# Identity matmuls by TensorE ahead of units before which the planner sees it idle, in a one-core kernel of two transformer layers

## The chip, the core and the metric

One core of a Trainium2 chip. The metric is the device time of one execution in microseconds; lower is better. The engines are TensorE (PE: matrix products and transposes into PSUM), VectorE (DVE), ScalarE (ACT), GpSimd (POOL) and SyncE (SP, which issues transfers). They run side by side and wait for each other by semaphores.

## What is computed

Two layers, one after the other, on `x` of 4 batches x 512 rows x 256 channels, both modulated by a vector per batch. The first is a gated linear recurrence with ternary weights and rounded activations, the second an attention block with 16 heads. Cut to what matters:

```
mod = chain of five bitlinear layers on silu(c)            # small, ahead of all batches
mx  = layernorm(x) * (1 + sc) + sh
i, f, g = bitlinear(mx, wi), sigmoid(bitlinear(mx, wf)), bitlinear(mx, wg)
h   = scan over rows of  f * h + silu(i) * (1 - f)
x   = x + g_msa * bitlinear(rmsnorm(h) * silu(g), wo)
x   = x + g_mlp * bitlinear(silu(gate) * y, wm2),  gate, y = bitlinear(mlp_in, wm1)
q, k, v = layernorm(x), modulated, @ qkv_w.T + qkv_b
x   = x + gate * (softmax(q k.T / 4 + mask) v @ proj_w.T + b)
x   = x + gate * (gelu(h @ fc1_w.T + b) @ fc2_w.T + b)
bitlinear(x, w): x is rms-normed, scaled by its row's largest absolute value, rounded; w is -1, 0 or 1 times its mean
```

## The kernel before

The first 80 to 95 us are a prologue: weights are loaded, made ternary, and the modulation is computed. Then the four batches go through the same steps, in pairs that share two slots of memory. A step is named by its batch and a short name. For one batch, in order: `zf`, `zi`, `zg` turn the rounded inputs of three ternary products (PE transposes by the identity `ident`; ACT reads the bank and takes the rounding constant off); `pf`, `pi`, `pg` are the products; `tf` and `td` turn the gate and the input of the recurrence, which DVE scans; `o` turns its result back; `w` and `pw` are the output projection; `m`, `G`, `Y` the first half of the ternary feed-forward part; `ty`, `pm` its second half; `xt`, `k`, `q`, `v` begin the attention. There `A` are scores of which DVE takes the row maxima (two banks each), `B` the scores less their maximum (ACT takes the exponential), `PV` the weighted sums, `a`, `pa`, `n`, `fc1`, `fc2` the rest.

PSUM has eight banks of 128 x 512 fp32. A function at import time, `plan`, simulates the five engines with a table of durations, gives every PE result its bank, and fixes the order in which each engine meets the steps (`woven` replays it). Planned times play no other part: on the chip only semaphores hold an engine. Planned time begins at 0 behind the prologue, with all engines free.

`BEFORE[unit]` are the units that had the bank ahead of a unit; `free` makes PE wait until they have been read. PE's program for a unit is: wait for the data (for `turned`, a count on a semaphore of DVE or ACT), wait for the bank, then the matmuls, of which the last signals `bank_full`. Just ahead of the first unit, `zf` of batch 0, PE waits for three row copies and for the parameters (lines 1490 and 1491):

```
        pe.wait_ge(row_copied, 3)
        pe.wait_ge(par_ready, 3)
```

The third copy is the last of ACT's line 1168. Lines that matter below: on PE 1488 (spread of rows, the last of the prologue), 1506 (`turned`), 1523 (products), 1566 (`o`), 1583 (`G`, `Y`), 1593 (`ty`), 1622 (`A`), 1648 (`B`), 1665 (`PV`); on ACT 1168 (row copies), 1226 (reads `zf`, `zi`, `zg`, `w`, `m`), 1235 (gates from `pf`, `pi`, `pg`), 1252 (reads `tf`); on DVE 1930 and 2108 (largest absolute values), 1947 (rounding), 1971, 2034 and 2056 (factors), 2019 (input of the scan), 2024 (scan), 2075 (reads `ty`); on POOL 1084 and 1091 (`z_i`, `z_g`, factors of a batch's inputs), 1100 (`gsg`, factor of the gate).

Of the kernel before, what the change touches and what calls it, by code (L numbers as in the profile page):

```python
# [20 lines left out]
P = 128  # L21
BATCH, SEQ, DIM = 4, 512, 256
# [368 lines left out]
    sp("gates_in", 0.5, late=5.0)  # L391


BANK, BEFORE, FULL, TAKEN, WHEN = {}, {}, {}, {}, {}


def plan():
# [73 lines left out]
    while left:  # L471
        moved = False
        for engine in engines:
            if clear[engine] > now + 1e-6:
                continue
            best = None
            for c in of_engine[engine]:
                key = head[c]
                if key is None or best and best[0] <= -level[key] or not ready(c, engine, key):
                    continue  # L480
                name, rank = key[1], -level[key]
                if engine == "PE" and unit_of(key):
                    name = unit_of(key)[1]
                    if name not in SAME and not rooms(name, now):
                        continue
                    if name in HELD and held[name] >= HELD[name] or name == "B" and (group or closing):
                        continue
                if engine == "ACT" and name in TABLE:
                    if group and (key[0] != group[0] or name not in group[1]):
                        continue  # L490
                    if not group and key[1:] in OPENS and held["B"]:
                        closing = True
                        continue
                if (engine == "POOL" or name in SHARED_PORT) and port > now + 1e-6:
                    continue
                best = rank, c, key
            if best is None:
                continue
            _, c, key = best
            _, took, late, _ = STEPS[key]  # L500
            name = key[1]
            if engine == "PE" and now < SLOW_UNTIL:
                took *= SLOW
            if engine == "ACT" and name in TABLE:
                if table != TABLE[name]:
                    took += TABLE_LOAD
                    table = TABLE[name]
                if key[1:] in OPENS:
                    group = key[0], GROUPS[key[1:]], OPENS[key[1:]]
                    closing = False  # L510
                if group and key[1:] == group[2]:
                    group = None
            end = now + took
            if engine == "POOL" or name in SHARED_PORT:
                port = end
            unit = unit_of(key) if engine == "PE" else None
            if unit:
                if unit[1] in SAME:
                    bank, width = BANK[key[0], SAME[unit[1]], key[2]], 1
                else:  # L520
                    bank, width = min(rooms(unit[1], now))[1], 1 + (unit[1] in WIDE)
                BANK[unit] = bank
                BEFORE[unit] = [owner_of[b] for b in range(bank, bank + width) if owner_of[b]]
                for b in range(bank, bank + width):
                    owner[b] = owner_of[b] = unit
                order[bank] += 1
                fulls[bank] += unit[1] != "O"
                TAKEN[unit], FULL[unit] = order[bank], fulls[bank]
                if unit[1] in HELD:
                    held[unit[1]] += 1  # L530
            unit = (key[0], name[:-1], *key[2:])
            if name.endswith("_") and unit in BANK:
                if unit[1] not in SAME.values():
                    for b in range(8):
                        if owner[b] == unit:
                            owner[b], bank_free[b] = None, end + late + SIGNAL
                events.append(end + late + SIGNAL)
                if unit[1] in HELD:
                    held[unit[1]] -= 1
            if late.__class__ is tuple:  # L540
                pipe = max(pipe, end) + late[1]
                late = pipe + late[2] - end
            WHEN[key] = now
            done[key] = (end, end + late + SIGNAL)
            clear[engine] = end
            events += [end, end + late + SIGNAL]
            place[c] += 1
            head[c] = CHAINS[c][1][place[c]] if place[c] < len(CHAINS[c][1]) else None
            ready_at[c] = None
            left -= 1  # L550
            moved = True
        if not moved:
            later = [t for t in events if t > now + 1e-6]
            assert later, [(e, CHAINS[c][1][place[c]]) for e in engines for c in of_engine[e] if place[c] < len(CHAINS[c][1])]
            now = min(later)
            events = later
# [29 lines left out]
def build(nc, d):  # L586
# [798 lines left out]
    def _(pe):  # L1385
# [107 lines left out]
        def free(*unit):  # L1493

            for before in BEFORE[unit]:
                taken(pe, *before)

        def turned(i, name, src, ready, count):

            for c in range(CT):  # L1500
                yield i, name, c
                if c == 0:
                    pe.wait_ge(ready, count)
                free(i, name, c)
                for t in range(TT):
                    last = nc.tensor.transpose(bank_of(i, name, c)[:, t * P:(t + 1) * P], src[:, t, c * P:(c + 1) * P], ident[:])  # L1506
                last.then_inc(bank_full[BANK[i, name, c]], 1)

        def by_token(i, name, xT, w, kts, *before, tern=0, wide=0):

            for a in range(CT):
                yield i, name, a
                if i < 2 and tern:
                    pe.wait_ge(tern_in, tern)
                if i < 2 and wide:
                    pe.wait_ge(tern_wide, wide)
                if a == 0:
                    for unit in before:
                        taken(pe, i, *unit)
                free(i, name, a)  # L1520
                for t in (2 * a, 2 * a + 1):
                    for k in range(kts):
                        last = nc.tensor.matmul(bank_of(i, name, a)[:, (t % 2) * DIM:(t % 2 + 1) * DIM], xT[:, k, t * P:(t + 1) * P],  # L1523
                                                w[:, k, :], start=k == 0, stop=k == kts - 1)
                last.then_inc(bank_full[BANK[i, name, a]], 1)

        def by_channel(i, name, n, w, xT, *before, ready=None, count=0):

            yield i, name, n
            if i < 1 and ready is not None:  # L1530
                pe.wait_ge(ready, count)
            for unit in before:
                taken(pe, i, *unit)
            free(i, name, n)
            for k in range(CT):
                last = nc.tensor.matmul(bank_of(i, name, n), w[:, k, n * P:(n + 1) * P], xT[:, k, :], start=k == 0, stop=k == CT - 1)  # L1536
            last.then_inc(bank_full[BANK[i, name, n]], 1)
# [17 lines left out]
        def mixer(i):  # L1555
            s, r = i % 2, i // 2
            yield from turned(i, "td", z3[s][:, 1], d1_ready[s], r + 1)
            for a in range(CT):
                yield i, "o", a
                if a == 0:  # L1560
                    taken(pe, i, "td", 0)
                    taken(pe, i, "td", 1)
                free(i, "o", a)
                for t in (2 * a, 2 * a + 1):
                    for c in range(CT):
                        last = nc.tensor.transpose(bank_of(i, "o", a)[:, (t % 2) * DIM + c * P:(t % 2) * DIM + (c + 1) * P],
# [5 lines left out]
            for t in range(TT):  # L1572
                for name, at in (("G", 0), ("Y", HID)):
                    for h in range(2):
                        yield i, name, t, h
                        taken(pe, i, "m", 1)
                        if i >= 2:
                            taken(pe, i - 2, "fc2", 1)
                        else:
                            pe.wait_ge(tern_wide, 5)  # L1580
                        free(i, name, t, h)
                        for c in range(CT):
                            last = nc.tensor.matmul(bank_of(i, name, t, h), xq[s][:, 0, c, t * P:(t + 1) * P],  # L1583
                                                    tern["wm1"][:, c, at + h * 512:at + (h + 1) * 512], start=c == 0, stop=c == CT - 1)
                        last.then_inc(bank_full[BANK[i, name, t, h]], 1)
            for k in range(KH):
                yield i, "ty", k
                if k == 0:
                    pe.wait_ge(yq_ready[s], r * 2 + 2)
                    pe.wait_ge(yqa_ready[s], r * 2 + 2)  # L1590
                free(i, "ty", k)
                for t in range(TT):
                    last = nc.tensor.transpose(bank_of(i, "ty", k)[:, t * P:(t + 1) * P], sgate[s][t][:, k * P:(k + 1) * P], ident[:])  # L1593
                last.then_inc(bank_full[BANK[i, "ty", k]], 1)
# [17 lines left out]
        def scores_for_max():  # L1612
            for i in range(BATCH):
                s, r = i % 2, i // 2
                for k in range(NA):
                    yield i, "A", k
                    if k % (NA // CT) == 0:
                        pe.wait_ge(stacks_in[i % 2][k // (NA // CT)], (i // 2 + 1) * STACKS)
                    free(i, "A", k)
                    for n in (2 * k, 2 * k + 1):  # L1620
                        h, t = n // PER * HPG + n % HPG, n // HPG % TT
                        last = nc.tensor.matmul(banks_of(i, "A", k)[:, n % 2], QS[s][0:A_ROWS, h, t * P:(t + 1) * P], KS[s][0:A_ROWS, h, :],  # L1622
# [3 lines left out]
        def turn_maxes():  # L1626
            for i in range(BATCH):
                s, r = i % 2, i // 2
                for g in range(HG):
                    yield i, "tm", g  # L1630
                    pe.wait_ge(nm_ready[s], r * HG + g + 1)
                    free(i, "tm", g)
                    for t in range(TT):
                        last = nc.tensor.transpose(bank_of(i, "tm", g).bitcast(BF16)[0:2 * HPG, t * P:(t + 1) * P],
                                                   nmb[:, s * HG + g, t].rearrange("p s j -> p (s j)"), identb[:])
# [33 lines left out]
        def turn_outputs():  # L1669
            for i in range(BATCH):  # L1670
                for g in range(HG):
                    yield i, "ot", g
                    taken(pe, i, "O", g)
                    free(i, "ot", g)
                    for t in range(TT):
                        last = nc.tensor.transpose(bank_of(i, "ot", g)[:, t * P:(t + 1) * P], oT[i % 2][:, g % 2, t * P:(t + 1) * P], ident[:])
                    last.then_inc(bank_full[BANK[i, "ot", g]], 1)
# [544 lines left out]
```

## Time and profile before

| | us |
|---|---|
| median of 3 runs (700.88 to 707.98) | 705.54 |
| the profiled execution | 706.7 |
| its span, first to last instruction | 704.9 |
| PE busy / DVE busy / ACT busy / POOL busy | 561.5 / 488.6 / 420.4 / 140.2 |
| weight loads (PEld, beside PE) | 313.7 |
| mean granted clock of PE, share of full | 0.921 |

Busy time is the union of an engine's instructions. PE runs at the clock that it is granted, at one of two levels, 1.2 and 2.4 GHz; a table of stretches shows which one as a share of the full one. In an engine's order of time a bracket says how long it was idle ahead of a row, and what ended that.

### The profile page before, as it was taken

Reading aid. Unit: us, or ns where it says so; the run is one execution under the profiler, and the core shown is the slowest. Engines: PE = TensorE matmul, PEld = TensorE weight load, DVE = VectorE, ACT = ScalarE, POOL = GpSimd, SP = SyncE. Lnnn points to the kernel's source line nnn. Section 1 sums busy time; section 2 is a strip of 40 time slices with the busy share of each in tenths; the row PEclk is TensorE's granted clock in tenths of the full one; section 3 lists DMA queues with packets and bytes.
Section 4 is the critical chain, followed back from the end, with each engine's and each line's share of the span. In section 5 each row is a group of like instructions: output and inputs, shape, how many; then the busy total and the mean of one; then the engine's idle time right before and its main releaser. Section 6 shows DMA issues by size and latency. Waiting matters only on the chain.

```text
span 704.9 us, 9559 instructions
## 1 busy us (share of the span) xinstructions
PE 561.5 (80%) x3116; PEld 313.7 (45%) x3127; DVE 488.6 (69%) x933; ACT 420.4 (60%) x797; POOL 140.2 (20%) x152
## 2 busy tenths in 40 slices
PE   0127925573569699997998799979989999999996
PEld 0127824342535223455572343836534342245575
DVE  1656777869886877679799957597798688751102
ACT  4689497286265076786336878843486656875410
POOL 1103044135161020113012324121132000010200
PEclk9999966596699879998999999989989999999999
DMA  7986630000004402430002013310100341000001
GB/s 287 418 304 240 225 114 0 2 0 0 1 2 138 136 0 66 143 115 0 1 1 89 3 50 96 125 54 1 60 1 2 103 138 35 2 1 0 1 1 60
DMA packets 26042, 53.17 MB, mean 75 GB/s; under 512 B 3825, under 2 KB 20213, under 8 KB 24073
## 3 DMA queue, kind: packets, MB, share of 16 engines
q1 hardware_dynamic: 25976, 52.53, 21.9%
q8 instruction: 26, 0.43, 0.2%
q14 instruction: 24, 0.19, 0.1%
q10 hardware_dynamic: 16, 0.02, 0.0%
HBM read 43.97 MB, written 8.45 MB: 74 GB/s over the span
## 4 chain that ended last, share of the span: by engine, by line
PE 51%; DVE 20%; issue 14%; ACT 5%; DVEq 4%; POOL 3%; POOLq 1%; ACTq 1%; DMA 1%
PE ps L1536 11%; PE ps L1665 7%; PE ps L1648 7%; DVE negm L2126 6%; PE ps L1696 6%; PE ps L1622 5%; PE ps L1523 5%; PE ps L1506 3%; PE ps L1593 2%; DVE arena L2092 2%; DVE amax L2108 1%; DVE xx L1927 1%; DVE arena L1947 1%; POOLq L1039 1%; DVEq L1710 1%
## 5 line engine op out<-in xcount | busy, mean ns | idle before, releaser
L2126 DVE TENSOR_REDUCE negm<-ps 128x2 f32<-128x1024 f32 x128 | 150.5, 1216 | 23.3 <-PE ps L1622 22.9
L1356 ACT ACTIVATE arena<-ps 128x512 f32<-128x512 f32 x256 | 135.1, 608 | 40.7 <-PE ps L1648 39.2
L1506 PE MATMUL ps<-ident,arena 128*128 128x128 f32 x320 | 52.3, 314 | 45.4 <-DVE arena L1947 38.6
L1622 PE MATMUL ps<-arena 97*128 97x512 bf16 x256 | 77.6, 398 | 12.7 <-DVE negm L2126 10.3
L1648 PE MATMUL ps<-arena 99*128 99x512 bf16 x256 | 81.1, 399 | 3.5 <-DVE arena L2092 1.4
L1665 PE MATMUL ps<-arena 128*32 128x512 f32 x512 | 70.4, 621 | 0.5 <-ACT arena L1356 0.2
L1506 PEld LDWEIGHTS ps<-ident,arena 128*128 128x128 f32 x320 | 42.7, 161 | 59.0 <-DVE arena L1947 30.5
L1536 PE MATMUL ps<-arena,w_fc 128*128 128x512 f32 x128 | 58.6, 605 | 0.0
L1696 PE MATMUL ps<-w_fc,arena 128*128 128x256 f32 x256 | 57.0, 380 | 0.1
L2155 DVE TENSOR_TENSOR arena<-ps,gates 128x512 f32<-128x512 f32 x16 | 11.1, 691 | 63.4 <-PE ps L1696 44.4
L1648 PEld LDWEIGHTS ps<-arena 99*128 99x128 bf16 x256 | 22.8, 100 | 68.4 <-issue 36.3
L1696 PEld LDWEIGHTS ps<-w_fc,arena 128*128 128x128 f32 x256 | 48.3, 190 | 8.0 <-issue 1.1
L1622 PEld LDWEIGHTS ps<-arena 97*128 97x128 bf16 x256 | 21.7, 99 | 56.8 <-DVE negm L2126 26.7
L1377 ACT ACTIVATE arena<-ps,cols 128x512 f32<-128x512 f32 x32 | 22.0, 687 | 37.7 <-PE ps L1536 37.7
L1163 ACT ACTIVATE xx<-arena 128x2048 bf16<-128x2048 f32 (+4 forms) x25 | 34.4, 1378 | 15.0 <-DMA arena<-in_wa 15.0
L1226 ACT ACTIVATE arena<-ps 128x512 bf16<-128x512 f32 x40 | 21.7, 595 | 31.5 <-PE ps L1506 31.5
L1523 PE MATMUL ps<-tern_all,arena 128*128 128x256 bf16 x256 | 34.1, 290 | 4.6 <-ACT arena L1226 2.7
L1536 PEld LDWEIGHTS ps<-arena,w_fc 128*128 128x128 f32 x128 | 24.6, 196 | 27.3 <-issue 26.4
L1116 POOL TENSOR_TENSOR arena<-arena,rows 128x1024 f32<-128x1024 f32 x12 | 28.1, 2359 | 35.1 <-DVE arena L2092 35.0
L1583 PE MATMUL ps<-tern_all,arena 128*128 128x512 bf16 x124 | 29.8, 378 | 5.5 <-ACT arena L1226 1.9
L1536 PE MATMUL ps<-arena,w_qkv 128*128 128x512 f32 x64 | 32.0, 627 | 2.3 <-ACT arena L1242 2.1
L1523 PEld LDWEIGHTS ps<-tern_all,arena 128*128 128x128 bf16 x256 | 26.0, 104 | 11.9 <-issue 7.6
(193 smaller groups left out, 953.4 us busy)
## 6 DMA issues: line engine op xcount, KB each, us to landing
arena<-in_wa SPq DMA_DIRECT2D x4, 2304.0 KB, 23.5
arena<-kparts_scratch SPq DMA_DIRECT2D x48, 128.0 KB
arena<-qparts_scratch SPq DMA_DIRECT2D x48, 128.0 KB
kparts_scratch<-arena SPq DMA_DIRECT2D x24, 128.0 KB, 2.2
qparts_scratch<-arena SPq DMA_DIRECT2D x24, 128.0 KB, 2.3
arena<-mod_scratch SPq DMA_DIRECT2D x6, 384.0 KB, 3.9
arena<-in_wm SPq DMA_DIRECT2D x1, 2048.0 KB, 9.9
xx<-in_x SPq DMA_DIRECT2D x4, 512.0 KB, 5.1
```

Source lines behind the costliest of these rows:

```text
L1116: nc.gpsimd.tensor_tensor(sgate[s][t], y[s][:, t], rows[:, ROWS["nm2"][0]:ROWS["nm2"][1]], ALU.mult).then_inc(yn_ready[s], 1)
L1163: nc.scalar.activation(absjunk[:, c % 2, 0:e - a], flat[:, a:e], ACT.Abs, accum_out=asum[:, c:c + 1]).then_inc(abs_done, 1)
L1356: nc.scalar.activation(PR[s][:, n % 2, j, :], bank_of(i, "B", e), ACT.Exp).then_inc(bank_taken[BANK[i, "B", e]], 1)
L1506: last = nc.tensor.transpose(bank_of(i, name, c)[:, t * P:(t + 1) * P], src[:, t, c * P:(c + 1) * P], ident[:])
L1523: last = nc.tensor.matmul(bank_of(i, name, a)[:, (t % 2) * DIM:(t % 2 + 1) * DIM], xT[:, k, t * P:(t + 1) * P], w[:, k, :], start=k == 0, ...
L1536: last = nc.tensor.matmul(bank_of(i, name, n), w[:, k, n * P:(n + 1) * P], xT[:, k, :], start=k == 0, stop=k == CT - 1)
L1583: last = nc.tensor.matmul(bank_of(i, name, t, h), xq[s][:, 0, c, t * P:(t + 1) * P], tern["wm1"][:, c, at + h * 512:at + (h + 1) * 512], s ...
L1622: last = nc.tensor.matmul(banks_of(i, "A", k)[:, n % 2], QS[s][0:A_ROWS, h, t * P:(t + 1) * P], KS[s][0:A_ROWS, h, :], start=True, stop=True)
L1648: nc.tensor.matmul(bank_of(i, "B", e), KS[s][0:B_ROWS, h, kt * P:(kt + 1) * P], QS[s][0:B_ROWS, h, :], start=True, stop=True).then_inc(ban ...
L1665: last = nc.tensor.matmul(bank_of(i, "O", g)[32 * j:32 * j + 32], V[s][:, kt, g * HPG + j, :], PR[s][:, n % 2, j, :], start=kt == 0, stop= ...
L1696: last = nc.tensor.matmul(bank_of(i, "fc2", a)[:, (t % 2) * DIM:(t % 2 + 1) * DIM], gelu[s][:, k, t * P:(t + 1) * P], w_fc2[:, k, :], star ...
L2126: nc.vector.tensor_reduce(negm[:, s * HG + g, t, j:j + 2], banks_of(i, "A", k), AX.X, ALU.max, negate=True).then_inc(bank_taken[BANK[i, "A ...
```

## The change

`plan` also notes for each PE unit how long PE and the unit's bank have both been free, in planned time, when the unit begins: `IDLE`. `free` then issues, behind its waits for the bank, a number of matmuls that follows from it. Each multiplies the bf16 identity `identb` (128 x 128) by itself, repeated four times to 512 columns, into the bank of the unit that comes next; the unit's own matmuls begin with `start=True` and overwrite it. In each unit's program `free` now stands ahead of the wait for the data, where it stood behind it.

```
+MARGIN, WINDOW = 0.8, 3.4
+
+
+def fillers(idle):
+
+    cold = min(idle - MARGIN, WINDOW)
+    return int(cold / 0.43 + max(0.0, idle - MARGIN - WINDOW) / 0.25) if cold > 0.8 else 0
...
                 BANK[unit] = bank
+                IDLE[unit] = now - max(clear["PE"], *bank_free[bank:bank + width])
...
             for before in BEFORE[unit]:
                 taken(pe, *before)
+            for _ in range(fillers(IDLE[unit])):
+                nc.tensor.matmul(bank_of(*unit), identb[:], bcast(identb[:], 1, SEQ // P), start=True, stop=True)
...
             for c in range(CT):
                 yield i, name, c
+                free(i, name, c)
                 if c == 0:
                     pe.wait_ge(ready, count)
-                free(i, name, c)
```

The same swap of lines stands in `by_token`, `by_channel`, `mixer`, `scores_for_max`, `turn_maxes` and `turn_outputs`. Of the planner's 760 units nine have planned idle time enough for a matmul: `zf` of batch 0 (20.72 us planned, 73 matmuls), `td` (2.46, 3), `o` (2.34, 3), `w` (10.34, 32), `zi` of batch 1 (2.85, 4), `m` of batch 0 (4.18, 7), `w` of batch 1 (8.25, 24), `ty` of batch 0 (7.66, 21), and the third `A` of batch 2 (1.70, 2): 169 in all.

PE's order from the end of the prologue to `w` of batch 0, before (128x128 with `ident` are transposes of `zf`, `zi`, `zg`, then after the products `tf` and `td`, `o` (line 1566) and `w`):

```order
L1483 MATMUL ps<-ident,mod1T 4x128 x4
L1488 MATMUL ps<-ident,nmT_room 4x128 x12
L1506 MATMUL ps<-ident,arena 128x128 x24
L1523 MATMUL ps<-tern_all,arena 128x256 x24
L1506 MATMUL ps<-ident,arena 128x128 x16
L1566 MATMUL ps<-ident,arena 128x128 x8
L1506 MATMUL ps<-ident,arena 128x128 x8
```

The same place in the changed kernel (its lines are numbered 10 to 12 higher; 1508 is the new matmul):

```order
L1493 MATMUL ps<-ident,mod1T 4x128 x4
L1498 MATMUL ps<-ident,nmT_room 4x128 x12
L1508 MATMUL ps<-identb 128x512 x73
L1518 MATMUL ps<-ident,arena 128x128 x24
L1535 MATMUL ps<-tern_all,arena 128x256 x24
L1518 MATMUL ps<-ident,arena 128x128 x8
L1508 MATMUL ps<-identb 128x512 x3
L1518 MATMUL ps<-ident,arena 128x128 x8
L1508 MATMUL ps<-identb 128x512 x3
L1578 MATMUL ps<-ident,arena 128x128 x8
L1508 MATMUL ps<-identb 128x512 x32
L1518 MATMUL ps<-ident,arena 128x128 x8
```

Nothing has changed places; 73, 3, 3 and 32 matmuls stand between. Further on PE's order around `w` of batch 1 (behind the last `G` and `Y` of batch 0, line 1583) and `ty` of batch 0 (line 1593), before:

```order
L1566 MATMUL ps<-ident,arena 128x128 x8
L1583 MATMUL ps<-tern_all,arena 128x512 x6
L1506 MATMUL ps<-ident,arena 128x128 x8
L1523 MATMUL ps<-tern_all,arena 128x256 x8
L1593 MATMUL ps<-ident,arena 128x128 x32
L1523 MATMUL ps<-tern_all,arena 128x256 x32
```

And in the changed kernel:

```order
L1578 MATMUL ps<-ident,arena 128x128 x8
L1595 MATMUL ps<-tern_all,arena 128x512 x6
L1508 MATMUL ps<-identb 128x512 x24
L1518 MATMUL ps<-ident,arena 128x128 x8
L1535 MATMUL ps<-tern_all,arena 128x256 x8
L1508 MATMUL ps<-identb 128x512 x21
L1605 MATMUL ps<-ident,arena 128x128 x32
L1535 MATMUL ps<-tern_all,arena 128x256 x32
```

Here 24 and 21 matmuls stand between, ahead of `w` and ahead of `ty`. The other engines' orders are as before.

## Rows read from the trace of the kernel before

**Rows 1.** The page's slices: granted clock of PE, in tenths, 40 equal slices

```profile
PEclk9999966596699879998999999989989999999999
```

**Rows 2.** Stretches: us, then busy PE, PEld, DVE, ACT, POOL, clock, DMA, GB/s

```profile
91.90:101.00 9.10, 0.04 (x1) 0.07 (x2) 7.00 (x12) 7.97 (x10) 5.69 (x5) 0.50 0.26 76
101.00:108.90 7.90, 7.10 (x32) 5.82 (x33) 7.18 (x23) 7.77 (x14) 0.00 (x0) 0.50 0.42 167
...
115.80:143.00 27.20, 13.60 (x58) 10.32 (x59) 22.21 (x53) 9.17 (x28) 10.38 (x12) 0.50 0.00 2
...
163.60:187.40 23.80, 8.75 (x39) 7.51 (x40) 20.45 (x44) 8.64 (x24) 5.24 (x10) 0.50 0.00 1
187.50:211.30 23.80, 15.53 (x92) 9.16 (x92) 21.33 (x47) 12.57 (x23) 13.05 (x11) 1.00 0.00 1
```

**Rows 3.** The same table, the last stretch to the end

```profile
420.00:704.90 284.90, 268.86 (x1320) 139.50 (x1323) 171.80 (x284) 161.18 (x311) 38.48 (x35) 0.97 0.14 42
```

**Rows 4.** PE in order of time: start, length, instructions, [idle ahead, releaser]

```profile
86.25 2.78 PE L1488 MATMUL ps<-ident,nmT_room 128*4 128x128 f32 x24
100.96 3.98 PE L1506 MATMUL ps<-ident,arena 128*128 128x128 f32 x16 [11.92 <-DVE arena L1947]
...
116.23 1.94 PE L1566 MATMUL ps<-ident,arena 128*128 128x128 f32 x8 [2.10 <-issue]
127.45 1.97 PE L1506 MATMUL ps<-ident,arena 128*128 128x128 f32 x8 [9.29 <-DVE arena L1947]
...
138.61 1.97 PE L1506 MATMUL ps<-ident,arena 128*128 128x128 f32 x8 [1.84 <-DVE arena L1947]
...
148.35 1.97 PE L1506 MATMUL ps<-ident,arena 128*128 128x128 f32 x16 [3.60 <-DVE arena L1947]
...
171.03 1.97 PE L1506 MATMUL ps<-ident,arena 128*128 128x128 f32 x8 [9.75 <-DVE arena L1947]
...
182.48 6.08 PE L1593 MATMUL ps<-ident,arena 128*128 128x128 f32 x32 [6.73 <-DVE arena L1947]
```

**Rows 5.** PE in order of time, places that give prices

```profile
197.09 3.40 PE L1583 MATMUL ps<-tern_all,arena 128*128 128x512 bf16 x15 [0.97 <-ACT arena L1226]
205.71 0.38 PE L1583 MATMUL ps<-tern_all,arena 128*128 128x512 bf16 x1
247.42 1.91 PE L1648 MATMUL ps<-arena 99*128 99x512 bf16 x4
400.25 3.68 PE L1593 MATMUL ps<-ident,arena 128*128 128x128 f32 x32 [1.07 <-DVE negm L2126]
409.51 1.06 PE L1665 MATMUL ps<-arena 128*32 128x512 f32 x8
```

**Rows 6.** ACT in order of time, around `zf` of batch 0

```profile
93.75 0.80 ACT L1168 ACTIVATE gates<-ps 4x768 f32<-4x768 f32 x1 [0.59 <-ACT gates L1168]
...
105.52 3.00 ACT L1226 ACTIVATE arena<-ps 128x512 bf16<-128x512 f32 x6
...
113.12 0.93 ACT L1235 ACTIVATE arena<-ps,dscale 128x256 f32<-128x256 f32 x2
```

**Rows 7.** DVE and POOL in order of time, behind ACT's gates of batch 0

```profile
111.75 1.23 DVE L2019 SCALAR_TENSOR_TENSOR arena<-arena 128x1024 f32<-128x1024 f32 x1 [1.21 <-ACT arena L1235]
114.19 2.35 POOL L1100 TENSOR_TENSOR arena<-arena,rows 128x1024 f32<-128x1024 f32 x1 [16.30 <-ACT arena L1235]
118.89 1.22 DVE L1930 TENSOR_REDUCE amax<-arena 128x4 f32<-128x1024 f32 x1 [2.76 <-POOL arena L1084]
```

**Rows 8.** DVE in order of time: its next pause, and the reads of `ty`

```profile
146.91 0.17 DVE L1937 SCALAR_TENSOR_TENSOR qscale<-ainv,rlimit 128x4 f32<-128x4 f32 x1 [1.37 <-POOL rlimit L1072]
...
186.19 0.69 DVE L2075 TENSOR_SCALAR arena<-ps 128x512 bf16<-128x512 f32 x1 [1.01 <-PE ps L1593]
187.72 0.69 DVE L2075 TENSOR_SCALAR arena<-ps 128x512 bf16<-128x512 f32 x1 [0.84 <-PE ps L1593]
188.60 0.69 DVE L2075 TENSOR_SCALAR arena<-ps 128x512 bf16<-128x512 f32 x1 [0.18 <-PE ps L1593]
```

More of the change, by code:

```diff
@@ L391, in tail_steps @@
     sp("gates_in", 0.5, late=5.0)
-BANK, BEFORE, FULL, TAKEN, WHEN = {}, {}, {}, {}, {}
+MARGIN, WINDOW = 0.8, 3.4
+def fillers(idle):
+    cold = min(idle - MARGIN, WINDOW)
+    return int(cold / 0.43 + max(0.0, idle - MARGIN - WINDOW) / 0.25) if cold > 0.8 else 0
+BANK, BEFORE, FULL, TAKEN, WHEN, IDLE = {}, {}, {}, {}, {}, {}
 def plan():
@@ L1516, in by_token @@
                     pe.wait_ge(tern_wide, wide)
+                free(i, name, a)
                 if a == 0:
@@ L1519, in by_token @@
                         taken(pe, i, *unit)
-                free(i, name, a)
                 for t in (2 * a, 2 * a + 1):
@@ L1531, in by_channel @@
                 pe.wait_ge(ready, count)
+            free(i, name, n)
             for unit in before:
                 taken(pe, i, *unit)
-            free(i, name, n)
             for k in range(CT):
@@ L1559, in mixer @@
                 yield i, "o", a
+                free(i, "o", a)
                 if a == 0:
@@ L1562, in mixer @@
                     taken(pe, i, "td", 1)
-                free(i, "o", a)
                 for t in (2 * a, 2 * a + 1):
@@ L1575, in mixer @@
                         yield i, name, t, h
+                        free(i, name, t, h)
                         taken(pe, i, "m", 1)
@@ L1580, in mixer @@
                             pe.wait_ge(tern_wide, 5)
-                        free(i, name, t, h)
                         for c in range(CT):
@@ L1587, in mixer @@
                 yield i, "ty", k
+                free(i, "ty", k)
                 if k == 0:
@@ L1590, in mixer @@
                     pe.wait_ge(yqa_ready[s], r * 2 + 2)
-                free(i, "ty", k)
                 for t in range(TT):
@@ L1616, in scores_for_max @@
                     yield i, "A", k
+                    free(i, "A", k)
                     if k % (NA // CT) == 0:
                         pe.wait_ge(stacks_in[i % 2][k // (NA // CT)], (i // 2 + 1) * STACKS)
-                    free(i, "A", k)
                     for n in (2 * k, 2 * k + 1):
@@ L1630, in turn_maxes @@
                     yield i, "tm", g
+                    free(i, "tm", g)
                     pe.wait_ge(nm_ready[s], r * HG + g + 1)
-                    free(i, "tm", g)
                     for t in range(TT):
@@ L1672, in turn_outputs @@
                     yield i, "ot", g
+                    free(i, "ot", g)
                     taken(pe, i, "O", g)
-                    free(i, "ot", g)
                     for t in range(TT):
```

## Prediction

> **What bounds the kernel now.** I read the page's slices first: the clock that TensorE (PE) is granted is not full in a part of the first third [rows 1]. The table of stretches says where. At 0.50, the lower of the two levels (1.2 of 2.4 GHz), lie 91.9 to 108.9, 115.8 to 143.0 and 163.6 to 187.4 us; PE works 7.1, 13.6 and 8.75 us in them [rows 2]. If all of that went at full clock, half of it, 14.7 us, would come back at most. Late in the kernel PE has no slack: from 420 us to the end it is busy 268.9 of 284.9 us [rows 3]. The order on each engine is fixed, so what is late when the attention begins is late at the end.
>
> Then I read PE's own order of time. The brackets are the waits that the change fills: 11.92, 2.10, 9.29, 1.84, 3.60, 9.75 and 6.73 us [rows 4]. They are not gaps of an engine with nothing to do; they are turns of a chain in which ACT, POOL and DVE quantise batches 0 and 1 between short matmul groups. In the two long cold stretches DVE is the engine without slack, busy 22.2 of 27.2 and 20.45 of 23.8 us [rows 2].
>
> **What is added.** Nothing is removed and no order changes. 169 matmuls of 512 columns stand ahead of nine units: 73 ahead of the first transpose of `zf` (batch 0), 3 ahead of `td`, 3 of `o`, 32 of `w`, 4 of batch 1's `zi`, 7 of `m`, 24 of batch 1's `w`, 21 of `ty`, 2 of an `A` of batch 2. The counts come from the planner's idle times, and they stand in PE's queue: once PE is there, all of them run, whether the data have come or not. So each place is a race between a count and a real wait.
>
> The price of one, at full clock: 15 matmuls of `G`/`Y` (bf16, 512 columns) take 3.40 us, one alone 0.38, so (3.40 - 0.38) / 14 = 0.216 us. At low clock twice that, 0.433; four of `B` there take 1.91 us, which fits [rows 5]. How long PE works before the clock rises, two places show. `ty` starts at 182.48 and works without a break, and the clock is low to 187.4 and full from 187.5: 5.0 us. `zf` starts at 100.96, and it is still low at 108.9, 8.0 us later, but PE had worked only 7.1 of those 7.9 us [rows 2, 4]. Fillers come without a break like `ty`, so I take 5.0. The ends are a rise at once, and 8.0.
>
> **The first place decides.** The planner counts 20.72 us of idle there, because its time begins at zero with PE free. On the chip PE spreads rows until 86.25 + 2.78 = 89.0 us, and then a wait that stands ahead of the fillers holds it for ACT's third row copy, which ends at 93.75 + 0.80 = 94.55 us [rows 4, 6]. So the fillers start at 94.55. `zf` could start at 100.96: there is room for 6.4 us, not for 20.7. They take 5.0 / 0.433 = 11.5 fillers at low clock and 61.5 x 0.216 = 13.3 us at full clock, 18.3 us in all, and end at 112.85. `zf` starts there, 11.9 us late. Its first bank holds four transposes; at full clock 32 take 3.68 us [rows 5], so four take about 0.6 with their tail, and ACT can read them from 113.5.
>
> Not all of the 11.9 counts. ACT read `zf` only at 105.52 before, since it had ternary weights and a rounding to do until then. ACT is 113.5 - 105.52 = 8.0 us late. From 105.52 to 114.05 its rows follow each other with no pause: six `L1226`, ten and two `L1235`, and two `L1252` [rows 6], which shows the first and the last of them. So a faster PE shortens nothing there. DVE's wait of 1.21 us and POOL's of 16.30 us are both ended by ACT's `L1235` [rows 7], and batch 1's products on POOL stand behind the one that waits. No engine has other work to put into the hole. So all are 8.0 us late. With a rise at once the fillers end at 94.55 + 15.8 = 110.3, 5.4 late; after 8.0 us, 9.5 late.
>
> **The other places are nearly free.** The 3 ahead of `td` cost 0.65 to 1.3 us while DVE makes its input for 1.23 us [rows 7]; the 3 ahead of `o` have 2.10; the 4 cost 0.9 to 1.7 in a wait of 1.84; the 7 cost 1.5 to 3.0 in 3.60. The 32, with 5.0 us at low clock, cost 5.0 + 20.5 x 0.216 = 9.4 in 9.29 and some 0.9 more, by which `o` ahead of them shrinks when it is not cold. The 24 follow dense work, 5.2 us in 9.75, and 10.4 if cold. The 21 cost 5.0 + 9.5 x 0.216 = 7.05 in 6.73 [rows 4]: `ty` is 0.3 us late; all at low clock they would be 21 x 0.433 - 6.73 = 2.4 late. The 2 of batch 2 cost 0.4 to 0.9 in a wait that I don't show; as DVE sets that part's pace, I take nothing.
>
> **What the clock gives back.** `o` of batch 0 is cold, but DVE stands behind it for POOL, 2.76 us ended by `L1084` [rows 7]: nothing. `w`, `pw`, `zf`, `pf`, `zi` and `zg` between 127 and 143 us are cold beside a DVE that has no pause until 146.91 us, and that one, 1.37 us, is ended by POOL [rows 8]: nothing, or at most a part of the 1.37. Batch 1's `w` (171.03) and the `pw` behind it lie beside DVE's other busy stretch: nothing. `ty` is the one clear gain: 32 transposes that lie mostly in the cold against 3.68 us at full clock, and DVE waits for them 1.01 + 0.84 + 0.18 = 2.0 us [rows 5, 8]. 2.0 less the 0.3 of lateness is 1.7.
>
> Sum: +8.0 - 1.7 = +6.3 us. The profiled execution took 706.7 us (its span 704.9), so it would be 713.0. It lies 1.2 above the median of the runs shown, 705.54; on that median I forecast 711.8, +0.9%.
>
> **Two rules beside the rows.** For a stream of weight loads and matmuls of 512 columns, the Trainium skill ("TensorE: Matmul & The Clock Gate", section "Back-to-back issue gap") gives about 0.131 us each. By it the 73 would end at 94.55 + 5.0 + 61.5 x 0.131 = 107.6, an estimate from that page, and ACT would be some 2.7 us late and not 8.0. The `G`/`Y` row is such a stream and is against it.
>
> The same page (section "HAM oscillation — how this bites in real kernels") counts half of the time at half clock as penalty and advises to leave no gaps. By it the fillers would be worth 14.7 us here. The 22.2 of 27.2 us of DVE are against it.
>
> **Rivals.**
> Slow rise (slower by over 1%): the clock rises after 8.0 us of fillers, as behind 100.96. The first place costs 9.5, the 21 ahead of `ty` end 2.4 late, and `ty`, cold again, gives nothing back: +11.9, 717.4 us. From a rise after 5.7 us on (8.35 + 0.7 - 2.0) the sum passes 7.05, which is 1%. For it: that one slow rise; against it: `ty`'s 5.0, which is unbroken work like the fillers. At its far end the clock never rises: 73 x 0.433 = 31.6 us, ACT 21 late, 727 or more.
> Not slower: the lateness at `zf` is caught up, and `ty`'s 2.0 us remain: 703.5. For it: ACT, not PE, held the chain until 105.52. Against it: POOL's 16.30 and DVE's 1.21 us are ended by ACT's read-out of these very banks.
> All cold work comes back on the path: 8.0 - 14.7 = -6.7, 698.8 us. For it: PE's groups are links of the chain; against it: DVE's busy stretches.
> Closer packing: fillers, which all load the same weights, pack like the 8 matmuls of `PV`, also of 512 columns, in 1.06 us [rows 5], 0.097 each after the first. The 73 end at 105.5, ACT is 0.6 late, 0.6 - 2.0: 704.1. Against it: `PV` fills only 32 columns of weights at a time, and the fillers all 128, as `G`/`Y`.
>
> **Chances.** The forecast 0.60, slow rise 0.19 (never rising within it, 0.03), not slower 0.11, all cold work back 0.05, closer packing 0.05. The forecast's own range, a rise after 3.5 to 6.5 us, is 7.25 - 2.0 to 8.75 + 1.1 - 2.0, that is 711 to 713.5; the three runs lie from 700.88 to 707.98, which blurs each case by some 2 us. 706 to 717 leaves out the quick cases and the coldest. About 1% (712.6 us here) is what a measurement of this kernel can tell from no change; it lies inside the forecast's own range. So: faster 0.04, within 1% 0.55, slower 0.41.
>
> **What would show it.** In the changed profile: 73 matmuls of the new line from about 94.6 to 113 us, with the granted clock full from about 99.5; `zf` starting near 112.9; ACT's `L1226` of batch 0 near 113.5 after a pause of some 8 us ended by PE; POOL's `gsg` near 122.2 in place of 114.19; `ty` in about 3.7 us, and DVE's 2.0 us of waits there gone. The prediction is wrong if `zf` starts well before 112 or after 115, if ACT's pause is not about 8 us, or if the DVE stretches beside the cold work get shorter.

## The result and the profile after

| | before | after |
|---|---|---|
| median of 16 runs, us | 705.27 | 711.69 |
| lowest to highest | 700.88 to 707.98 | 706.91 to 714.29 |
| ratio, 95% interval | | 1.0089, 1.0069 to 1.0110 |
| the profiled execution / its span | 706.7 / 704.9 | 711.66 / 709.8 |
| mean granted clock | 0.921 | 0.954 |

The changed kernel is 0.9% slower, at a higher clock. The page of after: busy times, then granted clock in 40 slices, beside [rows 1].

```profile
PE 594.4 (84%) x3296; PEld 323.2 (46%) x3296; DVE 490.1 (69%) x933; ACT 420.3 (59%) x797; POOL 139.8 (20%) x152
...
PEclk9999989889899959999999999999999999999999
```

PE is busy for 32.9 us more than before (561.5), which is what the new matmuls take (42.2 us on the page) less what the others save, some 9 us; DVE, ACT and POOL are busy for the same time within 1.5 us. The clock is at 0.8 or more in every slice but one, where five had 0.5 or 0.6 before.

PE in order of time in the changed kernel, from the first new matmuls to the first `A` (line 1508 is the new one; 1518 are the transposes of `zf` and its kin, 1535 the products, 1605 `ty`, 1548 `k` and `q`, 1634 `A`), beside [rows 4]:

```profile
94.19 18.22 PE L1508 MATMUL ps<-identb 128*128 128x512 bf16 x73 [5.43 <-ACT gates L1178]
112.25 2.78 PE L1518 MATMUL ps<-ident,arena 128*128 128x128 f32 x24
...
124.40 7.07 PE L1508 MATMUL ps<-identb 128*128 128x512 bf16 x32
134.69 1.09 PE L1518 MATMUL ps<-ident,arena 128*128 128x128 f32 x8 [3.22 <-DVE arena L1959]
136.62 1.87 PE L1535 MATMUL ps<-tern_all,arena 128*128 128x256 bf16 x8 [0.83 <-ACT arena L1236]
...
148.19 1.06 PE L1518 MATMUL ps<-ident,arena 128*128 128x128 f32 x8 [0.88 <-ACT arena L1272]
...
167.72 5.34 PE L1508 MATMUL ps<-identb 128*128 128x512 bf16 x24
177.59 1.97 PE L1518 MATMUL ps<-ident,arena 128*128 128x128 f32 x8 [4.53 <-DVE arena L1959]
...
182.00 5.79 PE L1508 MATMUL ps<-identb 128*128 128x512 bf16 x21
188.97 3.72 PE L1605 MATMUL ps<-ident,arena 128*128 128x128 f32 x32 [1.18 <-DVE arena L1959]
...
214.26 5.37 PE L1548 MATMUL ps<-arena,w_qkv 128*128 128x512 f32 x8 [2.02 <-ACT arena L1252]
...
236.55 1.03 PE L1634 MATMUL ps<-arena 97*128 97x512 bf16 x4
```

The 73 start when ACT's last row copy ends and occupy PE for 18.2 us; `zf` follows them with no wait at all, at 112.25 in place of 100.96. At the seven places that follow, PE still waits behind the new matmuls, for 0.17 us at batch 1's `zi` up to 4.53 us at batch 1's `w`, so there they were not too many. The two ahead of the `A` of batch 2 run behind the wait for its bank and not inside it; they make that `A` 0.4 us late, and PE waits 1.12 us right behind it. `ty` takes 3.72 us.

The other engines in the changed kernel, in order of time, beside [rows 6 to 8]: ACT's first read of `zf`, POOL's `gsg`, and on DVE the input of the scan, the wait for POOL ahead of batch 0's `m`, the four reads of `ty`, and the product with `nm1` that follows them.

```profile
112.89 3.04 ACT L1236 ACTIVATE arena<-ps 128x512 bf16<-128x512 f32 x6 [7.69 <-PE ps L1518]
121.43 2.35 POOL L1110 TENSOR_TENSOR arena<-arena,rows 128x1024 f32<-128x1024 f32 x1 [24.63 <-ACT arena L1245]
118.98 1.23 DVE L2031 SCALAR_TENSOR_TENSOR arena<-arena 128x1024 f32<-128x1024 f32 x1 [8.01 <-ACT arena L1245]
153.42 0.16 DVE L1949 SCALAR_TENSOR_TENSOR qscale<-ainv,rlimit 128x4 f32<-128x4 f32 x1 [0.65 <-POOL rlimit L1082]
190.96 2.47 DVE L2087 TENSOR_SCALAR arena<-ps 128x512 bf16<-128x512 f32 x4
193.36 1.21 DVE L2068 TENSOR_TENSOR arena<-arena,rows 128x1024 f32<-128x1024 f32 x1
```

Two rows of the kernel before that answer to the last of these and to the first `A`:

```profile
189.20 1.22 DVE L2056 TENSOR_TENSOR arena<-arena,rows 128x1024 f32<-128x1024 f32 x1
232.36 1.03 PE L1622 MATMUL ps<-arena 97*128 97x512 bf16 x4
```

The same steps, after less before, are a ladder:

| step | before | after | later by, us |
|---|---|---|---|
| ACT's third row copy ends | 94.55 | 94.14 | -0.41 |
| `zf` starts (PE) | 100.96 | 112.25 | 11.29 |
| ACT reads `zf` | 105.52 | 112.89 | 7.37 |
| `gsg` (POOL) | 114.19 | 121.43 | 7.24 |
| `w` (PE) | 127.45 | 134.69 | 7.24 |
| DVE after POOL, ahead of `m` | 146.91 | 153.42 | 6.51 |
| `ty` (PE) | 182.48 | 188.97 | 6.49 |
| DVE behind its reads of `ty` | 189.20 | 193.36 | 4.16 |
| first `A` (PE) | 232.36 | 236.55 | 4.19 |
| end of the span | 704.9 | 709.8 | 4.9 |

So the time is lost in one place, between 94 and 113 us, and comes back in two, 0.73 us ahead of `m` and 2.33 us at `ty`. Counted from the row copy, 7.65 us are lost and 4.60 are left when the attention begins. The two profiled executions lie 5.0 us apart, the medians 6.4, with an interval of 4.9 to 7.8 us (0.69% to 1.10% of 705.27).

### The profile page after: what moved, and what is told of

Its sections match the earlier page's. It is cut to its first block, busy times and chain, and to the rows that moved or that the text cites. A ratio compares the mean times of both kernels' runs of the same rounds, so it can differ in the third digit from the quotient of the medians.

```text
span 709.8 us, 9903 instructions
## 1 busy us (share of the span) xinstructions
PE 594.4 (84%) x3296; PEld 323.2 (46%) x3296; DVE 490.1 (69%) x933; ACT 420.3 (59%) x797; POOL 139.8 (20%) x152
## 4 chain that ended last, share of the span: by engine, by line
PE 52%; DVE 20%; issue 14%; DVEq 4%; ACT 4%; POOL 2%; POOLq 2%; DMA 1%; ACTq 0%
PE ps L1548 11%; PE ps L1677 7%; PE ps L1660 7%; DVE negm L2138 6%; PE ps L1708 6%; PE ps L1535 5%; PE ps L1634 5%; PE ps L1508 3%; PE ps L1518 2%; DVE arena L2104 2%; POOLq L1049 1%; DVE amax L2120 1%; DVE arena L1959 1%; PE ps L1605 1%; DVE xx L1939 1%
## 5 line engine op out<-in xcount | busy, mean ns | idle before, releaser
L1518 PE MATMUL ps<-ident,arena 128*128 128x128 f32 x320 | 45.5, 287 | 19.7 <-DVE arena L1959 13.3
L1518 PEld LDWEIGHTS ps<-ident,arena 128*128 128x128 f32 x320 | 38.0, 148 | 33.3 <-issue 14.0
L1508 PE MATMUL ps<-identb 128*128 128x512 bf16 x169 | 42.2, 409 | 6.1 <-ACT gates L1178 5.4
L1595 PE MATMUL ps<-tern_all,arena 128*128 128x512 bf16 x128 | 32.1, 395 | 3.2 <-issue 1.5
## 6 DMA issues: line engine op xcount, KB each, us to landing
arena<-in_wm SPq DMA_DIRECT2D x1, 2048.0 KB, 10.2
```

What stands on the lines that cost most here:

```text
L1508: nc.tensor.matmul(bank_of(*unit), identb[:], bcast(identb[:], 1, SEQ // P), start=True, stop=True)
```

## The experiments

Each kernel is the changed one with another count, in one case another width, in `free`; `unit` is the batch, the name and the number of what comes next. Each ratio is against the kernel before on the same chip, whose medians there were 705.68, 705.96 and 705.53 us in the three groups.

My theory was a race at each place: new matmuls cost only what runs on when the data are there and another engine waits, and they give back only what an engine waited for behind a cold group. The rivals were a tax (each of the 169 costs 6.4 / 169 = 0.038 us wherever it stands), the order (what costs is that the bank's wait now stands ahead of the data's), and, for the gains, that the next engine takes them back.

**The first place taken out.**

```
-            for _ in range(fillers(IDLE[unit])):
+            for _ in range(0 if unit == (0, 'zf', 0) else fillers(IDLE[unit])):
```

> The changed kernel without the 73 ahead of zf; the other 96 matmuls stay. Theory (the race at the first place is lost, the rest is nearly free): ACT reads zf at 105.5 as before, POOL's gsg is back near 114.2, and what the clock gave back stays: DVE's 2.0 us of waits ahead of its reads of ty are gone and some 0.7 us ahead of batch 0's m. So about 2.7 us less than the kernel before, near 702.5, ratio 0.996. Rival tax (each matmul costs wherever it stands, 6.4 us over 169): 96 of them cost 3.6 us, near 709. Rival order (the bank's wait ahead of the data's wait is what costs): near 709 to 711 too.

Measured: 702.59 us, ratio 0.9953 (0.9931 to 0.9975). 96 of the 169 together make the kernel faster, by 0.2% to 0.7%. In its profile ACT reads `zf` at 104.15 us with no pause ahead of it, `ty` takes 3.72 us, and DVE's wait ahead of batch 0's `m` is 0.63 us. The tax and the order fall.

**The first place alone.**

```
+            for _ in range(fillers(IDLE[unit]) if unit == (0, 'zf', 0) else 0):
```

> Only the 73 ahead of zf; none at the other eight places. Theory: zf starts near 112.5, ACT reads it near 113, 7.5 to 8 us late, and nothing comes back but what the clock keeps by itself: ty runs mostly cold again and DVE waits for it some 2 us. So +7.4 to +8 us, near 713, ratio 1.011. Rival tax: 73 of 169 of the 6.4 us, +2.8, near 708. Rival order: near 711.

Measured: 712.53 us, ratio 1.0111 (1.0078 to 1.0144). ACT and POOL, in order of time, and DVE's reads of `ty`:

```profile
111.11 3.05 ACT L1236 ACTIVATE arena<-ps 128x512 bf16<-128x512 f32 x6 [6.95 <-PE ps L1518]
119.64 2.35 POOL L1110 TENSOR_TENSOR arena<-arena,rows 128x1024 f32<-128x1024 f32 x1 [23.19 <-ACT arena L1245]
...
191.81 0.69 DVE L2087 TENSOR_SCALAR arena<-ps 128x512 bf16<-128x512 f32 x1 [1.01 <-PE ps L1605]
192.81 0.69 DVE L2087 TENSOR_SCALAR arena<-ps 128x512 bf16<-128x512 f32 x1 [0.31 <-PE ps L1605]
193.69 0.69 DVE L2087 TENSOR_SCALAR arena<-ps 128x512 bf16<-128x512 f32 x1 [0.18 <-PE ps L1605]
```

The whole loss is here, +7.8 us by the ratio (0.0111 x 705.68; the interval is 5.5 to 10.2), and DVE waits for `ty` again, 1.50 us in all where it was 2.03 in [rows 8]. In this execution the 73 took 17.48 us and ACT's pause was 6.95; so the lateness itself varies by some tenths with when the clock rises.

**The order alone.**

```
+            for _ in range(0):
```

> No matmul is added anywhere; only the wait for the bank stands ahead of the wait for the data. Theory: the same time as before within 1 us, near 705.3, ratio 1.000. Rival order: all or most of the 6.4 us is here.

Measured: 705.32 us, ratio 0.9992 (0.9964 to 1.0021). The turned-round waits cost nothing that can be seen.

**`ty` alone.**

```
+            for _ in range(fillers(IDLE[unit]) if unit == (0, 'ty', 0) else 0):
```

> Only the 21 ahead of ty of batch 0. Theory: ty takes about 3.7 us, the three DVE waits ahead of its reads of ty (2.0 us in all) are gone, so about 2 us less than before, near 703.3, ratio 0.997; ahead of that nothing moves, and batch 1's zg still holds ACT. Rival (DVE's or ACT's next wait takes the 2 us back by the time the attention begins): no change, A of batch 0 starts at 232.4 as before.

Measured: 703.82 us, ratio 0.9983 (0.9954 to 1.0012). PE around `ty`, DVE's reads of it, and DVE's wait ahead of `m`:

```profile
175.81 6.82 PE L1508 MATMUL ps<-identb 128*128 128x512 bf16 x21
182.74 3.72 PE L1605 MATMUL ps<-ident,arena 128*128 128x128 f32 x32
...
184.74 2.48 DVE L2087 TENSOR_SCALAR arena<-ps 128x512 bf16<-128x512 f32 x4
...
145.74 0.16 DVE L1949 SCALAR_TENSOR_TENSOR qscale<-ainv,rlimit 128x4 f32<-128x4 f32 x1 [1.42 <-POOL rlimit L1082]
```

The profile shows what was expected at the place: `ty` in 3.72 us and no wait in DVE's reads. The time fits (-1.9 us), but its interval reaches to 1.0012, so by time alone a gain isn't shown here. The wait ahead of `m` is whole; here nothing is put ahead of it. Whether a later wait takes the gain back, the first `A` shows, first in this kernel, then in the one with the order alone:

```profile
230.11 1.03 PE L1634 MATMUL ps<-arena 97*128 97x512 bf16 x4
```

```profile
232.21 1.03 PE L1634 MATMUL ps<-arena 97*128 97x512 bf16 x4
```

These two executions run alike up to `ty`: both wait 1.42 us ahead of `m`, and their third row copies end at 93.52 and 93.58 us. Behind its reads of `ty` DVE is 2.08 us earlier here (187.13 against 189.21), and the first `A` is 2.10 us earlier. So in the profile the gain is kept, and the rival falls.

**Half as many at the first place.**

```
+            for _ in range(36 if unit == (0, 'zf', 0) else fillers(IDLE[unit])):
```

> 36 in place of 73 ahead of zf, the other eight places as changed. Theory: they start near 94.2 and end near 104.5 (11.5 at low clock, 24.5 x 0.216), zf starts 4 us later than before, and ACT, busy with its own work until 105.5, still reads it without being late: ACT's pause ahead of its first L1236 is under 0.5 us. So the time of the kernel without any there, 702.6, ratio 0.996. Rival (PE being late is what counts, whoever reads): 4 us late, 706 to 707.

Measured: 702.76 us, ratio 0.9955 (0.9932 to 0.9977). PE and ACT, in order of time:

```profile
93.78 9.27 PE L1508 MATMUL ps<-identb 128*128 128x512 bf16 x36 [6.18 <-ACT gates L1178]
102.89 3.04 PE L1518 MATMUL ps<-ident,arena 128*128 128x128 f32 x24
...
104.69 3.00 ACT L1236 ACTIVATE arena<-ps 128x512 bf16<-128x512 f32 x6
```

`zf` starts some 2.7 us later than its data allow (this whole prologue is 0.8 us earlier than in [rows 4], so the data were there near 100.2), and ACT, with no pause ahead of its read, is not late. That is the free part of the lateness, by the chip.

**Half as many again.**

```
+            for _ in range(109 if unit == (0, 'zf', 0) else fillers(IDLE[unit])):
```

> 109 in place of 73 ahead of zf, the other places as changed. Theory: 36 more at full clock are 36 x 0.216 = 7.8 us, each of them on the path: ACT's pause grows from 7.7 to 15.5 us and the time from 711.7 to 719.4, ratio 1.020. Rival tax (6.4 us over 169 matmuls): 36 more are 1.4 us, 713.

Measured: 718.58 us, ratio 1.0171 (1.0140 to 1.0203). ACT:

```profile
120.43 3.04 ACT L1236 ACTIVATE arena<-ps 128x512 bf16<-128x512 f32 x6 [15.75 <-PE ps L1518]
```

ACT's pause is 8.06 us longer than with 73, 0.224 us for each of the 36. The median is 6.9 us above that of the changed kernel, and the ratio 1.0203 at most, so the expected 7.8 us are at the edge of the interval; the tax's 713 us, a ratio of 1.010, are outside it.

**The same number, a quarter as long.**

```
-                nc.tensor.matmul(bank_of(*unit), identb[:], bcast(identb[:], 1, SEQ // P), start=True, stop=True)
+                wide = 1 if unit == (0, 'zf', 0) else SEQ // P
+                nc.tensor.matmul(bank_of(*unit)[:, 0:wide * P], identb[:], bcast(identb[:], 1, wide), start=True, stop=True)
```

> 73 ahead of zf as changed, but of 128 columns in place of 512. Theory: it is their time, not their number: at low clock a quarter of 0.433, at full clock a quarter of 0.216, so they end 6 to 8 us after 94.2, near zf's own time or 1 us later; ACT isn't late, 702.6, ratio 0.996. Rival (their number: issue and weight loads set the pace, some 0.2 us each whatever the columns): as the changed kernel, 711.

Measured: 702.04 us, ratio 0.9953 (0.9935 to 0.9971). PE:

```profile
93.33 6.29 PE L1509 MATMUL ps<-identb 128*128 128x128 bf16 x73 [5.48 <-ACT gates L1178]
99.56 1.09 PE L1519 MATMUL ps<-ident,arena 128*128 128x128 f32 x8
```

73 matmuls in 6.29 us fit the room of 6.4 us, and the loss is gone. It was their time and not their number.

**More places, none of them too full.**

```
+MORE = {(0, 'zf', 0): 17, (0, 'pm', 0): 3, (1, 'm', 0): 6, (1, 'G', 0, 0): 3, (0, 'k', 0): 7}
...
+            for _ in range(MORE.get(unit, fillers(IDLE[unit]))):
```

> 17 ahead of zf, the other eight places as changed, and new: 3 ahead of pm of batch 0 (wait 1.3 us), 6 ahead of batch 1's m (1.9), 3 ahead of batch 1's first G (0.8), 7 ahead of batch 0's k (2.0). All of them fit their waits at full clock. Theory: 702.6 as without the 73, and k and q, whose first eight matmuls take 5.37 us because the clock falls just behind their start, take near 3.6 where it holds: up to 1.7 us less, 701 to 702.6. Rival (DVE ends the next wait anyway, or the fall of the clock doesn't hang on those waits): 702.6, and k still takes 5.4.

Measured: 699.81 us, ratio 0.9926 (0.9899 to 0.9952), the lowest of all. PE around `k`, and DVE's wait for it:

```profile
203.93 1.67 PE L1510 MATMUL ps<-identb 128*128 128x512 bf16 x7
206.11 3.67 PE L1550 MATMUL ps<-arena,w_qkv 128*128 128x512 f32 x8 [0.51 <-ACT arena L1254]
...
209.89 0.75 DVE L2130 SCALAR_TENSOR_TENSOR arena<-ps,cols,mask 128x512 bf16<-128x512 f32 x1 [2.94 <-PE ps L1550]
```

`k` and `q` take 3.67 us, as expected, and DVE waits 2.94 us behind them (4.64 in the changed kernel).

**`k` alone, and the same places without `k`.** First the one:

```
+            for _ in range(7 if unit == (0, 'k', 0) else 0):
```

> Only 7 ahead of k of batch 0, none elsewhere. Theory (each place gives back what DVE or ACT waits for behind it): the eight matmuls of k and q take 3.7 us in place of 5.4, DVE's wait behind them falls from 4.6 to 2.9 us, 1.7 us less, 704.2, ratio 0.9975. Rival (the clock that holds there is owed to all the fillers ahead of it together): k still takes 5.4 us, 706.

Measured: 702.80 us, ratio 0.9974 (0.9952 to 0.9996), as expected; the rival's 706 us lie outside. Then the other, with `MORE` as above less its last entry:

> As with more places filled, but without the 7 ahead of k. Theory: k and q take 5.4 us again, so 1.7 us more than with them, 701.5 (699.8 with them; 702.6 without any of the added places). Rival (the other three added places made the difference): 699.8 to 700.3.

Measured: 703.72 us, ratio 0.9977 (0.9952 to 1.0003). PE and DVE at `k`, first with `k` alone, then without it:

```profile
208.17 3.67 PE L1548 MATMUL ps<-arena,w_qkv 128*128 128x512 f32 x8 [0.51 <-ACT arena L1252]
...
211.95 0.75 DVE L2128 SCALAR_TENSOR_TENSOR arena<-ps,cols,mask 128x512 bf16<-128x512 f32 x1 [2.94 <-PE ps L1548]
```

```profile
205.88 6.74 PE L1550 MATMUL ps<-arena,w_qkv 128*128 128x512 f32 x8 [2.02 <-ACT arena L1254]
...
212.73 0.75 DVE L2130 SCALAR_TENSOR_TENSOR arena<-ps,cols,mask 128x512 bf16<-128x512 f32 x1 [6.01 <-PE ps L1550]
```

Seven matmuls in a wait of 2 us are enough by themselves to keep `k` at full clock, whatever was filled ahead. Without them `k` and `q` took 6.74 us, worse than the 5.37 I had reckoned with: in that execution the clock fell right behind their start (0.53 over 205.9 to 212.5 us), as it also did in the kernel with 36 (6.71 us). DVE's wait behind `k` is 2.94 or 2.95 us in the three kernels with the seven and 4.33 to 6.01 in the ten without, so this place is worth 1.4 to 3.1 us, as the clock happens to fall. The time without `k` misses what I expected: 701.5 us lie below its interval, 702.1 to 705.7. 1.4 of the 2.2 us too much are in DVE's wait (6.01 in place of 4.64); what the rest is isn't shown. The other three added places show no gain of their own.

**Three places alone.**

```
+LEAN = {(1, 'zi', 0): 4, (0, 'ty', 0): 21, (0, 'k', 0): 7}
...
+            for _ in range(LEAN.get(unit, 0)):
```

> Three places alone: 4 ahead of batch 1's zi, 21 ahead of ty, 7 ahead of k; none ahead of zf, td, o, m and the two w. Theory: these are the places behind which ACT or DVE waits for PE; the 32 and 24 ahead of w give nothing, since the clock falls again in the rest of those waits and DVE has other work there. So zg's 0.7, ty's 2.1 and k's 1.7: 4.5 us less than before, 701.4, ratio 0.9937. Rival (the clock at zg and ty hangs on the 32 and 24 ahead of w): zg's part or ty's is missing, 702.5 or more.

Measured: 700.64 us, ratio 0.9930 (0.9904 to 0.9957). PE at `zg`, DVE's wait ahead of `m`, and DVE's reads of `ty`:

```profile
139.87 1.92 PE L1520 MATMUL ps<-ident,arena 128*128 128x128 f32 x8 [1.25 <-ACT arena L1274]
...
145.85 0.16 DVE L1951 SCALAR_TENSOR_TENSOR qscale<-ainv,rlimit 128x4 f32<-128x4 f32 x1 [1.40 <-POOL rlimit L1084]
...
183.50 2.48 DVE L2089 TENSOR_SCALAR arena<-ps 128x512 bf16<-128x512 f32 x4
```

32 matmuls give what 132 gave (699.81; the intervals overlap almost wholly), and the rival's 702.5 us lie at the very edge of the interval (698.8 to 702.5). But the reason is only partly mine: `ty` and `k` come out as expected, while `zg` is cold here (1.92 us) and the wait ahead of `m` whole (1.40). As far as `zg` goes, the rival is right. The 4 ahead of `zi` don't do it alone: in all seven kernels that also have the 32 ahead of `w` and the 3 ahead of `td` and of `o`, `zg` takes 1.06 or 1.07 us and that wait is 0.63 to 0.65; in the six that don't, `zg` takes 1.62 to 1.97 and the wait is 1.12 to 1.42. Which of these matmuls is needed was not separated. So `ty` and `k` should have given 3.8 us, and the time shows 4.9 (3.0 to 6.8). The 24 ahead of batch 1's `w` are not needed: `ty` is at full clock without them.

## Why the prediction held, and where its terms were off

**The median.** 711.8 us were forecast, 711.69 measured. That they lie so close is in part luck. The steps named in the sum, +6.3, came to +4.3 in the profile (below), and the two profiled executions differ by 5.0; behind the first `A` the one before took 472.5 us (704.9 - 232.36), the other 473.25, 0.7 more. The experiments agree with the profile: the first place alone costs 7.8 us, the other eight give back 3.3 (0.0047 x 705.68), which makes 4.5, with some 3 us of uncertainty. The medians differ by 6.4, and 4.9 is the least that their interval allows. What the rest is stays open. One execution is a coarse measure here, as the clock doesn't rise and fall at the same points in each: in the kernel with the order alone the transposes of `m` took 3.65 us in place of the 1.97 before, and DVE waited 2.27 us for PE ahead of batch 1's scan, where it waited 0.82 before.

**The first place.** Start 94.55 forecast, 94.19 measured; length 18.3 and 18.22; `zf` at 112.85 and 112.25. ACT's lateness 8.0 was forecast, and 7.37 came out; 0.41 of the difference is an earlier prologue. That a part of `zf`'s lateness is free, since ACT is busy until 105.5, is shown by the kernel with 36, which costs nothing; that the rest is on the path one for one, by the one with 109. The passing on to POOL and DVE without loss is the ladder's 7.24 from `gsg` to `w`.

**The stream's price.** 32 took 7.07 us, that is (7.07 - 0.38) / 31 = 0.216 us each, as the `G`/`Y` row had it. The rival of closer packing is out. The Trainium skill's 0.131 us ("TensorE: Matmul & The Clock Gate", section "Back-to-back issue gap") doesn't hold for these matmuls.

**The clock's rise.** 5.0 us were taken. The stretches of the changed kernel have the 73 at low clock at first and at full clock behind:

```profile
94.60:101.00 6.40, 6.40 (x21) 2.46 (x20) 6.09 (x11) 6.19 (x6) 1.90 (x3) 0.67 0.47 117
101.00:113.00 12.00, 12.00 (x60) 5.88 (x59) 9.17 (x27) 4.24 (x8) 0.00 (x0) 1.00 0.27 104
```

At 0.67 the 6.4 us hold 2.2 us of full clock ((0.67 - 0.50) / 0.50 x 6.4), so, if it rose once, it rose near 98.8, 4.6 us after the start. The rival of a slow rise is out.

**The refunds were mis-sized.** `ty` was put at 1.7 and gave 2.33: the 21 took 5.79 us, not 7.05, so the clock rose sooner after they began; `ty` was not late, and DVE had no wait left. Why sooner isn't shown: in the other kernels that have the 21 they took 5.49 to 6.83 us, each time behind the same `w` and `pw`. The group `zg` was taken as nothing ("or at most a part of the 1.37"), and 0.72 of the 1.37 went. That step was wrong: a wait that POOL ends can hang on PE two links up, by `zg`, ACT's sums of squares and POOL. In the executions where `zg` is cold throughout the wait is 1.37 to 1.42, where it is warm 0.63 to 0.65. Refunds of 3.05 in place of 1.7, and a lateness smaller by 0.6: that makes 4.3 of the forecast 6.3 in the profile.

**The rest of the cold work.** That batch 0's `w` beside DVE gives nothing held: it ran in 1.09 in place of 1.97, and the ladder did not move. `pw` and batch 1's `zf` and `pf` ran cold in the changed kernel too (1.87, 1.94 and 1.86 us), so it can't show what they are worth; `pf` ran in 1.03 in the kernel with three places, and the wait ahead of `m` was whole there, 1.40. In all PE's own work became some 9 us shorter, and some 3 us came back on the path; the rest lay beside DVE's work or in PE's own waits. By the Trainium skill's penalty ("TensorE: Matmul & The Clock Gate", section "HAM oscillation — how this bites in real kernels") all of the cold work would have given 14.7 us, an estimate. Its advice against long idle gaps held at `ty`, where another engine waits for the cold group behind a gap of 6.73 us. The two kernels that fill the waits ahead of both `ty` and `k`, and leave out the 73, are 0.7% faster.

**Not caught up.** That the lateness at `zf` would be absorbed is refuted by the kernel with the first place alone, +1.1%.

## What to carry to other kernels

Work put into a wait is a race, and a count worked out from a plan's idle time is right only where the plan's clock agrees with the chip's: check the start of the plan first, where it knows nothing of what came ahead. Price it from the trace: when can the engine begin, when are the data there, and when does the next engine look at the result. Only what lies beyond the last of these costs, and here it cost one for one. To gain, look for the cold groups behind which another engine has a wait, and fill just the wait ahead of these; here three places (32 matmuls, 700.64 us) did as much as the fullest set, 699.81, against 705.5 to 706.0 before, and two of them, `ty` and `k`, are where the profile shows a wait gone or shorter.

## What I had not expected

At `k` a short fill held the clock. Seven matmuls, 1.67 us in a wait of 2.0 us, took `k` and `q` from 5.37 or 6.74 us to 3.67. The 32 ahead of `w`, 7.07 us long, kept `w` warm, but not what came next: PE rested 3.22 us behind them at a clock of 1.00, did `w` in 1.09 us and rested 0.83, and from 136.6 us on the clock was 0.50, so the `pw` right behind took 1.87 us, cold again.

The clock also fell where PE was never idle for long. In the changed kernel, two stretches of the first `A`s:

```profile
238.00:245.50 7.50, 4.34 (x16) 0.96 (x14) 7.50 (x7) 0.00 (x0) 0.00 (x0) 1.00 0.65 193
245.70:262.50 16.80, 14.81 (x42) 3.65 (x43) 15.03 (x23) 7.49 (x13) 0.62 (x2) 0.50 0.00 1
```

Between 238.0 and 245.5 PE had no wait over 0.61 us, each one for DVE's maxima, and then it worked 14.8 of 16.8 us at the low level. There the wait is for the bank itself, so the new matmuls, which go into that bank, can't fill it. This was not tried in another form.
